# A recommender tower on one core: the first chunk's table lookups in full precision, the split of the tables spread over three periods

**Profiler page.** The page is one execution under the profiler, slowest core; times in us unless marked ns, Lnnn a source line. Parts: engine busy times, 40 slices in busy tenths (PEclk is TensorE's granted clock), DMA queues, the critical chain, the costliest instruction groups (busy, mean ns, idle before and its releaser), DMA issues.

```text
span 370.2 us, 14048 instructions
## 1 busy us (share of the span) xinstructions
PE 332.7 (90%) x6275; PEld 312.9 (85%) x6275; DVE 241.1 (65%) x282; ACT 163.0 (44%) x325; POOL 255.5 (69%) x274
## 2 busy tenths in 40 slices
PE   0785677988999899999999999998999999998887
PEld 0674566887999799998999989897999999997886
DVE  3875167998866768686776769484785779551132
ACT  2443156483444434353444533363444544364432
POOL 5777777777777777777777777777777777775000
PEclk9988599998999999999999999999999999999989
DMA  6945796874644536253553636263553636243120
GB/s 182 246 122 139 192 239 130 200 218 106 150 112 114 134 101 140 77 144 102 140 121 104 147 108 140 69 159 89 130 132 105 141 105 142 54 126 95 23 69 3
DMA packets 50206, 46.72 MB, mean 126 GB/s; under 512 B 30673, under 2 KB 41952, under 8 KB 50146
## 3 DMA queue, kind: packets, MB, share of 16 engines
q1 hardware_dynamic: 38830, 21.03, 22.8%
q0 software_dynamic: 8512, 17.45, 19.8%
q10 hardware_dynamic: 2804, 7.34, 6.9%
HBM read 38.70 MB, written 7.09 MB: 124 GB/s over the span
## 4 chain that ended last, share of the span: by engine, by line
PE 79%; POOL 10%; issue 6%; DMA 2%; DVE 1%; ACT 1%; DVEq 0%
PE ps_hot L420 38%; PE ps_g L458 13%; POOL rows L402 10%; PE ps_xt L441 7%; PE ps_m L463 6%; PE ps_m L464 6%; PE ps_m L465 6%; DMA rows<-tbl,idx_sb 1%; PE ps_m L500 1%; DMA idx_sb<-idx 1%; DVE onehot L739 1%; PE ps_xt L458 0%; DVE w_lo L802 0%; PE ps_hot L463 0%; PE ps_m L431 0%
## 5 line engine op out<-in xcount | busy, mean ns | idle before, releaser
L402 POOL DMA_INDIRECT rows<-tbl,idx_sb x266 | 254.7, 957 | 83.4 <-issue 80.2
L739 DVE TENSOR_TENSOR onehot<-ids_b,ps_row 125x1024 fp32r<-125x1024 int32 (+1 forms) x171 | 191.2, 1150 | 44.3 <-PE ps_hot L420 35.3
L420 PE MATMUL ps_hot<-onehot,tab_hi 125*128 125x256 f32 x642 | 113.1, 296 | 0.9 <-DVE onehot L739 0.9
L420 PE MATMUL ps_hot<-onehot,tab_lo 125*128 125x256 f32 x642 | 106.1, 285 | 0.0
L420 PEld LDWEIGHTS ps_hot<-onehot,tab_hi 125*128 125x128 f32 x642 | 91.0, 195 | 3.4 <-DVE onehot L739 1.1
L420 PEld LDWEIGHTS ps_hot<-onehot,tab_lo 125*128 125x128 f32 x642 | 90.4, 194 | 0.0
L602 ACT COPY X<-ps_xt 128x512 f32<-128x512 f32 x68 | 45.3, 666 | 60.9 <-PE ps_xt L441 60.5
L458 PE MATMUL ps_g<-X 128*27 128x27 f32 x3968 | 54.2, 194 | 7.6 <-issue 3.6
L458 PEld LDWEIGHTS ps_g<-X 128*27 128x27 f32 x3968 | 44.2, 106 | 19.4 <-issue 4.9
L592 ACT COPY X<-ps_hot 128x256 f32<-128x256 f32 x75 | 52.4, 699 | 5.4 <-PE ps_hot L420 5.3
L609 ACT COPY G<-ps_g 128x216 f32<-128x216 f32 x62 | 21.1, 340 | 74.9 <-PE ps_g L458 73.0
(11 more groups left out here) (68 smaller groups left out, 226.5 us busy)
## 6 DMA issues: line engine op xcount, KB each, us to landing
ids_b<-ids_rows SPq DMA_DIRECT2D x75, 128.0 KB
z_dram<-G SPq DMA_DIRECT2D x16, 432.0 KB, 2.8
rows<-tbl,idx_sb POOLq DMA_INDIRECT x266
tab_raw<-tbl ACTq DMA_DIRECT2D x7, 448.0 KB
z_raw<-z_dram SPq DMA_DIRECT2D x48, 52.0 KB
tab_raw<-tbl ACTq DMA_DIRECT2D x3, 560.0 KB
dense_x<-dense_t SPq DMA_DIRECT2D x8, 128.0 KB
z_raw<-z_dram SPq DMA_DIRECT2D x48, 6.5 KB
```

The lines of the kernel that those rows point to most:

```text
L402: pool.indirect_dma_start(rows[:, k % RS, i, :], None, cold_tables[q], bass.IndirectOffsetOnAxis(ap=idx_sb[:, T, q - Q0:q - Q0 + 1], axis= ...
L420: last = nc.tensor.matmul(acc, w[0:KP, K0[q] + k, :], onehot[0:KP, n % OH, k - k0, :], start=(k == 0 and w is tab_hi), stop=(k == KT[q] - ...
L739: nc.vector.tensor_tensor(onehot[0:KP, n % OH, 0:k1 - k0, :], ids_b[0:KP, tn % IDS:tn % IDS + 1, :].broadcast_to([KP, k1 - k0, CHUNK]), ps ...
```

**Timings so far.**

- time, median of 3 runs: 372.14 us (371.26 to 376.38)
- the profiled execution: its time, its span: 371.97 us, 370.2 us
- mean granted clock of TensorE: 0.972
- TensorE busy: 332.7 us, 90%
- GpSimd busy: 255.5 us, 69%
- VectorE busy: 241.1 us, 65%
- ScalarE busy: 163.0 us, 44%
- TensorE busy at 0 to 60 us, by tens: 1.19, 6.97, 9.18, 2.52, 9.28, 6.65 us
- TensorE and VectorE busy at 60 to 80 us: 19.04 and 18.36 us
- granted clock at 20 to 30, 30 to 40, 40 to 50 us: 0.83, 0.74, 0.75
- casts of high parts of tables, `tab_hi`: 1.04 to 1.32 us each

**Reference program.**

```python
e = jnp.stack([tbl_0[ids[:, 0]], ..., tbl_25[ids[:, 25]]], axis=1)      # 26 tables of 128 columns
all_vecs = jnp.concatenate([dense_proj[:, None, :], e], axis=1)          # (2048, 27, 128)
interactions = jnp.einsum('bnd,bmd->bnm', all_vecs, all_vecs)
rows, cols = np.triu_indices(27, k=1)
z = jnp.concatenate([dense_proj, interactions[:, rows, cols]], axis=1)
h = jnp.concatenate([z, dense_proj], axis=1)                             # (2048, 607)
h = jnp.maximum(h @ W_top1 + b_top1, 0.0)                                # 512
h = jnp.maximum(h @ W_top2 + b_top2, 0.0)                                # 256
y = h @ W_top3                                                           # 1
```

**Patch.** In chunk 0 the five hot tables are multiplied unsplit in full precision (F32), with one-hot matrices of that type in the same place. The high parts are cast later, by a schedule over periods 0 to 2 (`HI_AT`, `LO_AT`), and directly behind each cast ScalarE itself copies the high part to PSUM, in place of TensorE's `hi_to_psum`. `hot_lo` of one of the first five tables waits until chunk 0 has used the raw table. Loads of tables 8 and 9 are issued somewhat later, the weights are loaded late in period 2 and split in period 3.

```diff
 MLP_ORDER = (("h1", 0), ("h1", 1), ("h1", 2), ("h1", 3), ("h2", 0), ("h2", 1), ("y", 0))
 W_ITEMS = 6
-W_PERIOD, W_ADD_SLOT, W_AT = 2, 5, {6: 0, 7: 1, 8: 2, 9: 3, 10: 4, 11: 5}
-LATE_PERIOD, LATE_AT = 1, {3: 5, 5: 6, 7: 7, 9: 8, 11: 9}
-LATE_LOAD_AT = {(0, 10): 5, (0, 12): 6, (1, 1): 7, (1, 3): 8, (1, 5): 9}
+LOAD_AT = {(0, 10): 5, (0, 12): 6, (1, 1): 7, (1, 4): 8, (1, 7): 9}
+HI_AT = {(0, 5): 0, (0, 7): 1, (0, 9): 2, (0, 11): 3, (0, 12): 4, (1, 2): 5, (1, 5): 6, (1, 8): 7, (1, 11): 8, (2, 2): 9}
+LO_AT = {(0, 6): 0, (0, 8): 1, (0, 10): 2, (0, 12): 3, (1, 0): 4, (1, 3): 5, (1, 6): 6, (1, 9): 7, (1, 12): 8, (2, 3): 9}
+W_LOAD_AT = {(2, 5): 0, (2, 6): 1, (2, 7): 2, (2, 8): 3, (2, 9): 4, (2, 10): 5}
+W_ADD_AT = (2, 12)
+W_HI_AT = {(3, s): s for s in range(W_ITEMS)}
+W_LO_AT = {(3, s + 1): s for s in range(W_ITEMS)}
 HEAD_DENSE_SLOT = 5
-W_LOAD_AT = {0: 0, 1: 1, 2: 2, 3: 3, 4: 4, 5: 5}
...
         ident = sb("ident", [P, P])
-        ident_r = sb("ident_r", [P, P], F32R)
         ones = sb("ones", [P, 1])
         row_no_i = sb("row_no_i", [P, 18], I32)
...
         tab_lo = sb("tab_lo", [P, KTOT, D], F32R)
+        with nc.sbuf_tensor("onehot_raw", [P, OH, PIECE, CHUNK], F32) as onehot_raw:
+            pass
         onehot = sb("onehot", [P, OH, PIECE, CHUNK], F32R)
         rows = sb("rows", [P, RS, GB, D])
...
         hot_hi_ready = sem("hot_hi_ready")
         hot_lo_ready = sem("hot_lo_ready")
-        ident_r_ready = sem("ident_r_ready")
         hi_in_psum = sem("hi_in_psum")
         wd_ready = sem("wd_ready")
...
                     pe.wait_ge(hot_in_x, tn - 1)
                 acc = ps_hot[:, tn % 2, 0:CHUNK]
-                for w in (tab_hi, tab_lo):
-                    if c <= 1 and part == 0:
-                        pe.wait_ge(hot_hi_ready if w is tab_hi else hot_lo_ready, q + 1)
+                if c == 0:
+                    if part == 0:
+                        pe.wait_ge(hot_loaded[q], 32)
                     for k in range(k0, k1):
-                        last = nc.tensor.matmul(acc, w[0:KP, K0[q] + k, :], onehot[0:KP, n % OH, k - k0, :],
-                                                start=(k == 0 and w is tab_hi),
-                                                stop=(k == KT[q] - 1 and w is tab_lo))
+                        last = nc.tensor.matmul(acc, tab_raw[0:KP, K0[q] + k, :], onehot_raw[0:KP, n % OH, k - k0, :],
+                                                start=k == 0, stop=k == KT[q] - 1)
+                else:
+                    for w in (tab_hi, tab_lo):
+                        if c == 1 and part == 0:
+                            pe.wait_ge(hot_hi_ready if w is tab_hi else hot_lo_ready, q + 1)
+                        for k in range(k0, k1):
+                            last = nc.tensor.matmul(acc, w[0:KP, K0[q] + k, :], onehot[0:KP, n % OH, k - k0, :],
+                                                    start=(k == 0 and w is tab_hi),
+                                                    stop=(k == KT[q] - 1 and w is tab_lo))
                 last.then_inc(onehot_used, 1)
-            def hi_to_psum(q):
-                pe.wait_ge(hot_hi_ready, q + 1)
-                if q > 0:
-                    pe.wait_ge(hot_lo_ready, q)
-                for b in range(2):
-                    last = nc.tensor.matmul(ps_m[0:KP, b, :], ident_r[0:KP, 0:KP],
-                                            tab_hi[0:KP, K0[q] + 4 * b:K0[q] + 4 * b + 4, :], start=True, stop=True)
-                last.then_inc(hi_in_psum, 1)
             def turn(T, b):
...
             pe.wait_ge(ident_ready, 1)
-            pe.wait_ge(ident_r_ready, 1)
-            hi_to_psum(0)
             for T in range(NTILE):
                 pieces = pieces_of(T)
                 for s in range(slots(T)):
                     if s in pieces:
-                        cc, q, part = pieces[s]
-                        if T == 0 and part == 0 and q + 1 < HOT[0]:
-                            hi_to_psum(q + 1)
-                        hot_piece(cc, q, part)
+                        hot_piece(*pieces[s])
                     if T > 0 and s in GRAM_AT:
                         gram(T - 1, GRAM_AT[s])
...
                     if mlp_at(T, s):
                         mlp_item(*mlp_at(T, s))
-                    if T == LATE_PERIOD and s - 1 in LATE_AT:
-                        hi_to_psum(LATE_AT[s - 1])
             mlp_item(LC - 1, "h1", 3)
             for h in range(GSTEPS):
...
                 nc.scalar.copy(table(tab_hi, q), table(tab_raw, q)).then_inc(hot_hi_ready, 1)
+                act.wait_ge(hot_hi_ready, q + 1)
+                if q > 0:
+                    act.wait_ge(hot_lo_ready, q)
+                nc.scalar.copy(ps_m[0:KP, :, :].rearrange("p b n -> p (b n)"),
+                               tab_hi[0:KP, K0[q]:K0[q] + 8, :].rearrange("p k d -> p (k d)")).then_inc(hi_in_psum, 1)
             for q in range(4):
...
             act.wait_ge(iota_ready, 2)
             nc.scalar.copy(ps_row[:, 0:18], row_no_i[:, :]).then_inc(row_no_ready, 1)
-            hot_hi(0)
-            act.wait_ge(ident_ready, 1)
-            nc.scalar.copy(ident_r[:, :], ident[:, :]).then_inc(ident_r_ready, 1)
             load_table(act, 4)
-            hot_hi(1)
-            hot_hi(2)
             for T in range(NTILE):
                 c, t = divmod(T, TILES)
...
                     if before:
                         hot_evac(*before)
-                        if T == 0 and before[1] + 3 < HOT[0]:
-                            hot_hi(before[1] + 3)
                     if T > 0 and s in GRAM_AT:
                         gram_evac(T - 1, GRAM_AT[s])
...
                     if T == 0 and s == HEAD_DENSE_SLOT:
                         dense_copy(0)
-                    if (T, s) in LATE_LOAD_AT:
-                        load_table(act, LATE_LOAD_AT[T, s])
-                    if T == LATE_PERIOD and s in LATE_AT:
-                        hot_hi(LATE_AT[s])
-                    if T == W_PERIOD and s in W_LOAD_AT:
-                        load_w(act, W_LOAD_AT[s])
-                    if T == W_PERIOD and s in W_AT:
-                        w_item(W_AT[s])
+                    if (T, s) in LOAD_AT:
+                        load_table(act, LOAD_AT[T, s])
+                    if (T, s) in HI_AT:
+                        hot_hi(HI_AT[T, s])
+                    if (T, s) in W_LOAD_AT:
+                        load_w(act, W_LOAD_AT[T, s])
+                    if (T, s) in W_HI_AT:
+                        w_item(W_HI_AT[T, s])
                     if s == Z_SLOT[t] and T > 1:
                         z_item(T - 2)
...
                     dve.wait_ge(onehot_used, n - OH + 1)
                 row0 = (0 if KT[q] == 8 else 8) + k0
-                nc.vector.tensor_tensor(onehot[0:KP, n % OH, 0:k1 - k0, :],
+                into = onehot_raw if c == 0 else onehot
+                nc.vector.tensor_tensor(into[0:KP, n % OH, 0:k1 - k0, :],
                                         ids_b[0:KP, tn % IDS:tn % IDS + 1, :].broadcast_to([KP, k1 - k0, CHUNK]),
                                         ps_row[0:KP, row0:row0 + k1 - k0].rearrange("p (k o) -> p k o", o=1
...
             def hot_lo(q):
+                if q < HOT[0]:
+                    dve.wait_ge(onehot_used, pieces_until(0, q))
                 dve.wait_ge(hi_in_psum, q + 1)
...
             nc.vector.memset(ps_g[:, :], 0.0).then_inc(g_zero, 1)
             dve.wait_ge(row_no_ready, 1)
-            onehot_piece(0)
-            onehot_piece(1)
-            hot_lo(0)
-            onehot_piece(2)
+            for n in range(OH - 1):
+                onehot_piece(n)
             for T in range(NTILE):
                 c, t = divmod(T, TILES)
...
                         n = PIECE_NO[pieces[s]] + OH - 1
-                        if T == 0 and pieces[s][2] == 0 and pieces[s][1] + 1 < HOT[0]:
-                            hot_lo(pieces[s][1] + 1)
                         if n < len(PIECES):
                             onehot_piece(n)
...
                     if s > 0 and mlp_at(T, s - 1):
                         mlp_item(*mlp_at(T, s - 1))
-                    if T == LATE_PERIOD and s - 1 in LATE_AT:
-                        hot_lo(LATE_AT[s - 1])
-                    if T == W_PERIOD and s == W_ADD_SLOT:
+                    if (T, s) in LO_AT:
+                        hot_lo(LO_AT[T, s])
+                    if (T, s) == W_ADD_AT:
                         add_dense_weights()
-                    if T == W_PERIOD and s - 1 in W_AT:
-                        w_item(W_AT[s - 1])
+                    if (T, s) in W_LO_AT:
+                        w_item(W_LO_AT[T, s])
                     if s - 1 == Z_SLOT[t] and T > 1:
                         z_item(T - 2)
```

**Forecast.** TensorE, 90% busy, was taken to bound most of the kernel, GpSimd's gathers the first two periods. 372.1 - 2.4 (end of second period) - 1 (weights) + 1 (ScalarE's copies) = 369.7 us, range 365.8 to 374.

**Outcome.** The edit cost 1.3% of the run time.

The changed kernel took 377.75 us (median of 4 runs, 374.74 to 380.17) against 372.65 us before, a ratio of 1.013 with an interval of 1.007 to 1.019. A second set, with 12 runs beside 24 of the kernel before on another chip, gave 377.15 against 374.34 us, 1.0076 (1.0033 to 1.0118). So the change costs about 1%, 3 to 5 us, where 2.4 us of gain had been forecast. A ratio compares the fast executions of a kernel with the fast ones of the kernel before beside it, so it is not the quotient of the two medians.

The account below looks back on a forecast made before the run.

Parts of the forecast that it names:

- the term for the weights: VectorE, 18.4 of 20 us busy at 60 to 80 us, loses the dense weights to the fourth period: perhaps 1 us gained.
- the gain of 2.4 us at the end of period 1: After the turn at 59.35 us, TensorE's 0.95 us wait and two copies (0.72, 0.70 us) go: about 2.4 us gained.
- The full-precision pieces: Chunk 0's lookups: 1.7 us a piece instead of 0.96; ten cost about 7.6 us more, offset by removed copies and gather waits.
- The stated way to the other side: Full-precision pieces at the low clock take 3.4 us each, first period ends 9 us later, waits absorb half: kernel 376 us.
- ScalarE's copies: Ten copies to PSUM of about 1.05 us, directly behind casts, may delay emptying the single gram bank: 1 us charged.
- TensorE keeps the gain from there on: From the third period, begun about 2.4 us earlier, TensorE is nearly full and so keeps that gain to the end.

**Why the prediction was wrong.**

It forecast 369.7 us, 2.4 us less than before, in a range of 365.8 to 374; the change measured 377.75 us, and in a second set 0.8% more than the kernel before. The direction was wrong. The step that failed is the term for the weights, 1 us of gain; the gain of 2.4 us at the end of period 1 was not reliable either, and the program's length, which the change shortens, was not in the sum at all.

**The main cause, as far as shown: the weights in period 3.** The prediction entered the weights' move from period 2 to period 3 as 1 us of gain for a busy VectorE. The relief is there: period 2 takes 17.4 to 18.6 us in four traces of the change (two of them with 20 more products on TensorE, of the identity matrix with itself, that nobody reads and that serve as a control), and 19.0 to 20.5 us in three with the weights left in period 2. But it is paid back more than once: period 3 takes 25.0 to 26.3 us in the same four and 21.6 to 22.2 us in the same three, so the two periods together are 1.2 to 2.7 us longer with the move, like compared with like. TensorE's idle time in period 3 shows it in all eleven traces: 0.4 to 0.7 us in the four kernels without the move (the kernel before is one), 3.3 to 6.3 us in the seven with it. In the kernel before, with this move alone, the time went up by 1.07% (0.67 to 1.46), the size of the whole outcome.

The timeline names the waits. ScalarE stands at the first cast of weights until VectorE's sum, begun at 83.85 us, is done, and empties the gram bank behind it, so that TensorE waits 1.23 us for the bank (2.9 us in another trace, 0.68 us before); and it waits 1.32 us for the last low part before the first product of the layers. Period 3 is where the layers begin, and so the split of the weights has a reader close behind. The half clock does not explain the loss: in the second trace of the change period 3 took 25.87 us at a mean granted clock of 0.93, and with the weights put back 22.18 us at 0.87. The loads were moved too, into 5 us instead of 11, and the DMA share at 82 to 86 us rose from 0.76 to 1.15; with the loads alone put back early the move cost 0.55% (0.15 to 0.94) instead of 1.07%, in another set and with overlapping intervals, so their part is not shown.

**What the times do not confirm.** With the weights put back the changed kernel took 1.0122 of the kernel before, no less than the change (1.0076 beside it). Only with 20 unread products added to both was it faster, 0.9904 against 0.9946 in one set and 0.9897 against 0.9936 across two, 0.4%, and these intervals overlap. So inside the change the times give the move some 0.4%, not clear of nothing, and what the rest of the 1% is stays open. Part of the difference to the 1.07% alone is seen in the traces: the three kernels with the weights in period 3 and as many products on TensorE as before (the weights moved alone, the same with early loads, the change with the copies given back to TensorE) have, beside the waits above, an issue wait of 3.50, 2.11 and 2.68 us at the same product of period 3's gram burst, and no other kernel has it there. The kernel before has the same TensorE program as two of them and does not wait there; why is open. And with the weights put back periods 2 and 3 still take 41.1 to 42.5 us, against 39.05 us in the one trace before. The last table's split, which the kernel before makes by 68 us and the change at 69.7 to 73.6 us in period 2, beside the weights if they are left there, may be why; no run tests it.

**The full-precision pieces: right.** 1.7 us a piece was estimated and 1.66 us measured (3.62 us for two pieces, the last record's tail of 0.3 us off). The extra time lay before 40 us, where rows were waited for, as forecast. The stated way to the other side, pieces at the half clock, did not happen: the granted clock at 20 to 30 us is 1.00, better than before (0.83), and in that trace it first falls to one half at 35.7 us, behind the last piece.

**The gain at the end of period 1: the work went, the gain did not come reliably.** TensorE's two copies and the wait of 0.95 us for a high part behind the last full turn are gone, and 2.3 us of the forecast 2.4 us stood in one trace (64.66 against 66.96 us for the first gram product of period 2). But three traces with the change's first two periods give 64.66, 68.06 and 68.44 us, and three with those of the kernel before 66.96, 65.55 and 66.77 us: the one trace was luck. What the sum left out is what the emptied stretch turns into: with nothing else to do TensorE waited 4.48 us in one piece for rows and then ran at the half clock for 6.8 us. With the wait filled with unread products the clock was 1.00 at 56 to 66 us and period 2 began at 65.2 and 65.9 us; with the same products at the program's start, at 66.9 and 66.7 us. So this clock is worth about 1 to 2 us in single traces, and in the times it cannot be told from nothing (0.9936 against 0.9946). The Trainium skill, TensorE: Matmul & The Clock Gate, section "HAM oscillation — how this bites in real kernels", describes such a burst that starts cold after a wait for a transfer; the 1.20 and 1.05 us half pieces against 0.64 us at the full clock agree with it.

**ScalarE's copies: small.** 1 us was charged; with them given back to TensorE the ratio was 1.0057 instead of 1.0076, inside both intervals. They did delay the emptying of the last turned rows of period 0, a wait of 5.6 us that was not forecast and seems to have cost nothing, since the next rows came later still.

**"TensorE keeps the gain from there on": the step left out.** Later periods were taken as unchanged. They are not, though no work in them changed: in two traces of the change periods 4 to 15 took 239.2 and 238.7 us instead of 242.0, the tail 25.2 and 25.8 us instead of 22.1. What changed is the length of TensorE's program: without its ten copies it has 20 products fewer, 6255 records instead of 6275. Sorted by that number, periods 4 to 15 and the tail together, the same work in all eleven kernels, take 262.3 to 264.5 us with 6275 records, 264.1 to 264.5 us with 6255, and 260.4 to 263.1 us with 6295 (the change and 20 unread products, of two records each). So the change's own shortening is worth less than 1 us in the traces, but the 20 products brought about 3 us, and in the times 1.3% in the changed kernel wherever they stood, 1.0076 to 0.9946 and 0.9936, more than the change took. With them the change, weights in period 3 and all, is below the kernel before; as the kernel before was never run with 20 more products, no run says whether it would gain as much.

That the waits follow the place in TensorE's program is shown: the tail's gram burst has two issue waits in all three traces with 6255 records (1.62 and 2.37 us in one), one in the four with 6275 and the four with 6295, and the two stand 128 products apart. That the place is a bound between blocks of code is inferred: before each of these waits a transfer of code ends, some 1.4 us ahead of the wait's end (in the changed kernel at 353.0 us, and the wait at 354.39 us; before at 351.0 and 352.44 us). The Trainium skill, Runtime: NRT & Kernel Launch, section "Instruction fetch mechanics", says that an engine's program is streamed in 16 KiB blocks of 256 instructions and that crossing a bound is mostly hidden. The 0.82 MB in 50 packets of code in the profile before agrees with the size, and 128 products with a weight load each are 256 instructions; the waits of 1.6 to 2.7 us in bursts of short products show that here it is not hidden.

**What to carry to other kernels.**

Work that prepares operands belongs where the bottleneck engine waits anyhow; before moving it to a "less busy" period, look for its first reader and for what stands behind it in the same engine's order. Look at what a wait becomes when the work that lay in it is taken out. Spreading loads as the slots allow is cheap: seven in 5 us raised the share of the DMA engines, which gathers and code also use, from 0.76 to 1.15, though what that costs is not shown. And when TensorE's program changes in length, compare stretches that the change does not touch, and run a control with as many idle instructions, in the kernel before too: a shift of the code can be as large as the effect.

**What was unexpected of the hardware.**

Issue waits of TensorE follow the position in its program. In the last four gram steps, 256 records with as many weight loads in some 3 us, the kernel before waited 2.15 us once and the changed one, with 20 products fewer ahead, 1.62 and 2.37 us; with 20 unread products added and the weights put back it was 2.17 us once. With the weights' loads bunched, one such wait in period 3 took 3.50 us in one trace and 2.68 us in another, and 2.1 us with the loads spread.
